# Main loop reordered, scores and values on row tiles, Newton steps on GpSimd, third attention in halves on column tiles

### What is the reference?

```python
xn = layernorm(x)                                  # (2, 2048, 128)
# 1. Nystrom attention: 16 heads of 8, 64 landmarks, full float32
attn1 = softmax(q @ k_l.T); attn2 = softmax(q_l @ k_l.T)
attn3 = softmax(q_l @ k.T)                         # "third attention": 64 landmarks x 2048 keys a head
att = (attn1 @ (pinv(attn2, 6) @ (attn3 @ v))) @ Wout + bout
# 2. six layers on xn: 16 heads of 64, local windows of 32
for i in range(6):
    q, k, v = split(shift_tokens(x) @ Wqkv[i])     # shift: half the features come from the token before
    q, k = rotate(l2norm(q) * qs), rotate(l2norm(k) * ks)
    sim = q_window @ k_window_and_previous.T * 8   # 32 x 64 a window and head, masked
    x = softmax(sim) @ v_windows @ Wo[i] + x
    hg = layernorm(shift_tokens(x)) @ W1[i] + b1[i]
    x = (a * gelu(gate)) @ W2[i] + b2[i] + x       # a, gate = split(hg)
return x_input + att + x
```

### What was edited?

Third attention: the 2048 scores are made, reduced to a maximum and exponentiated in two halves of 1024, with the two maxima and the two sums combined by small operations. TensorE does the first half of the next pair's scores, then two transposes of this pair, then the second half. The products with `v` put four key blocks on four column tiles of 32 (`bank[6][32 * i:32 * i + 32]`), each with the 32 columns of a group of heads; a matrix `pick` sums the four partial results in the product that transposed them before.

Main loop: scores take the two heads of a pair as separate products, each on 64 rows and 32 columns; values take each head on its 64 rows and 64 columns. `qb` and `pT` lose their zeros, and each is copied out of PSUM by one full copy in place of two half-height ones. A new `wo` load puts the heads in the matching order. The Newton steps of both norms and the floor on the sums of squares go from VectorE to GpSimd. The rotation's `rs` is written with its halves swapped, so that GpSimd adds it to `rc` in one operation in place of two. All blocks of a step are put in a new order on every engine: residual add at lag 5 (was 6), GpSimd's product of `e` with `rden` at lag 3 (was 2), the value half of the feed-forward at lag 8 (was 7).

```diff
 # weights
-            sp.dma_start(wo_sb[:, :, :], wo[layer, :, :, :]).then_inc(wo_in, 16)
+            for x in range(2):
+                for h in range(2):
+                    sp.dma_start(wo_sb[rows(x), h:HEADS // 2:2, :], wo[layer, rows(h), x:HEADS // 2:2, :]).then_inc(wo_in, 16)
...
 # third attention, TensorE (new functions, and the step)
+                        def scores(u, half):
+                            after(pe, b_e, 2 * (u.g - 1) + half)
...
+                            for c in (2 * half, 2 * half + 1):
...
+                            last.then_inc(b_s, 1)
+                        def products(u, j):
...
+                            for i in range(4):
+                                last = nc.tensor.matmul(
+                                    bank[6][32 * i:32 * i + 32, 0:P], vt[:, 4 * j + i, u.n // 2 * 32:u.n // 2 * 32 + 32],
+                                    p3T[:, j % 2, i * P:(i + 1) * P], start=(j == 0), stop=(j == 3))
...
+                                scores(u, 0)
+                            u = at(1)
+                            if u:
+                                transposes(u, 0)
+                                transposes(u, 1)
+                            u = at(0)
+                            if u:
+                                scores(u, 1)
...
-                                        last = nc.tensor.matmul(
-                                            bank[6][0:2 * NDH, 0:P], vt[:, n, u.n * 2 * NDH:(u.n + 1) * 2 * NDH],
-                                            p3T[:, j % 2, i * P:(i + 1) * P], start=(n == 0), stop=(n == BT - 1))
...
+                                products(u, 0)
+                                transposes(u, 2)
+                                products(u, 1)
+                                transposes(u, 3)
+                                products(u, 2)
+                                products(u, 3)
...
 # main loop, GpSimd
+                            nc.gpsimd.tensor_tensor(r1[:, :], r0[:, h, :], r0[:, h, :], ALU.mult).then_inc(nt_sq, 1)
...
+                            nc.gpsimd.tensor_tensor(r2[:, :], r1[:, :], ss[:, h, :], ALU.mult).then_inc(nt_half, 1)
...
+                            nc.gpsimd.tensor_scalar(r1[:, :], r2[:, :], -0.5 * R_SCALE ** 2, 1.5, ALU.mult, ALU.add).then_inc(nt_sum, 1)
...
+                            nc.gpsimd.tensor_tensor(r[:, h, :], r1[:, :], r0[:, h, :], ALU.mult).then_inc(r_ready, 1)
...
+                            whole = rc[:, u.half, 0, :, :, :].rearrange("p h f d -> p (h f d)")
+                            nc.gpsimd.tensor_tensor(whole, whole, rs[:, u.half, 0, :, :, :].rearrange("p h f d -> p (h f d)"), ALU.add)\
...
+                            nc.gpsimd.tensor_scalar(ss[:, u.half, :], ss0[:, :], 1e-24, None, ALU.max).then_inc(ss_ready, 1)
...
 # main loop, ScalarE
-                            for hp in range(2):
-                                last = nc.scalar.copy(qb[rows(hp), :, :, hp, :],
-                                                      bT[rows(hp), :].rearrange("p (c w q) -> p c w q", c=UP, w=WINS))
+                            nc.scalar.copy(qb[:, :, :], bT[:, :].rearrange("p (c q) -> p c q", c=UP)).then_inc(qb_ready, 1)
...
+                            nc.scalar.copy(pT[:, u.half, :, :], bX[:, :].rearrange("p (i j) -> p i j", i=4)).then_inc(pT_ready, 1)
...
 # main loop, TensorE
-                                    last = nc.tensor.matmul(
-                                        bS[rows(w % 2), i:i + 2 * WIN], qb[:, c, w, :, :].rearrange("p a q -> p (a q)"),
-                                        kb[:, u.half, c, w * WIN:w * WIN + 2 * WIN], start=False, stop=True, skip_group_check=True)
+                                    for a in range(2):
+                                        at_row = (w % 2 * 2 + a) * WIN
+                                        last = nc.tensor.matmul(
+                                            bS[at_row:at_row + WIN, i:i + 2 * WIN], qb[rows(a), c, w * WIN:(w + 1) * WIN],
+                                            kb[rows(a), u.half, c, w * WIN:w * WIN + 2 * WIN], start=False, stop=True, skip_group_check=True)
...
-                                        last = nc.tensor.matmul(
-                                            by_pair[rows(h), a, :, w, :], v2[:, u.slot, w, u.half, a * 2 + h, :],
-                                            pT[:, u.half, a * 2 + w // 2, w % 2 * 2 + h, :, :], start=True, stop=True)
+                                        j = (w % 2 * 2 + h) * WIN
+                                        for x in range(2):
+                                            last = nc.tensor.matmul(
+                                                by_head[rows(x), a, h, w, :], v2[rows(x), u.slot, w, u.half, a * 2 + h, :],
+                                                pT[rows(x), u.half, a * 2 + w // 2, j:j + WIN], start=True, stop=True)
```

More of the change, by code:

```diff
@@ L570, in step @@
                             if u:
-                                for j in (0, 1):
-                                    copy_transposed(act, nc.scalar.copy, u.g, j)
+                                for j in range(3):
+                                    after(act, b_tr, 4 * u.g + j)
+                                    after(act, b_u, 4 * u.g + j - 2)
+                                    nc.scalar.copy(p3T[:, j % 2, :], bank[4 + j % 2][:, :]).then_inc(b_pT_act, 1)
                             u = at(0)
@@ L615, in step @@
                                 after(pe, b_zT, u.g - 1)
[L617 to L623, removed]
@@ L904, in step @@
                         if u:
-                            for k, used in enumerate((q_used, k_used)):
-                                after(pool, used, u.g)
-                                for hf in range(2):
-                                    dst = rc[:, u.half, k, :, hf * HALF:(hf + 1) * HALF]
-                                    last = nc.gpsimd.tensor_tensor(dst, dst, rs[:, u.half, k, :, (1 - hf) * HALF:(2 - hf) * HALF], ALU.add)
-                            last.then_inc(rot_ready, 1)
@@ L940, in step @@
                             nc.scalar.preload_act_table_set("natural_log_exp_and_others")
-                        t = own(2)
-                        if t is not None:
-                            after(act, d_o, t)
-                            after(act, d_y, t - 1)
-                            nc.scalar.copy(oTa[:, :], bT[:, 0:P]).then_inc(d_oT, 1)
+                        u = at(0)
+                        if u:
+                            for layer in range(1, DEPTH):
+                                s = u.g - 2 * FIRST[layer - 1]
+                                c = slice((s - 1) * PIECE, s * PIECE)
+                                if 1 <= s <= PIECES:
+                                    act.wait_ge(w_in[(s - 1) % 2], 16 * (PIECES // 2 * layer + (s - 1) // 2 + 1))
+                                    for read in (q_mm, k_mm, v_mm):
+                                        after(act, read, final_unit(layer - 2))
+                                    nc.scalar.copy(wqkv_hi[:, layer % 2, c], stage[:, (s - 1) % 2, :]).then_inc(w_high, 1)
                         u = at(0)
@@ L977, in step @@
-                        u = at(7)
-                        if u and u.half == 1:
-                            after(act, f2_tr, u.n)
-                            after(act, f2_val, u.n - 1)
-                            nc.scalar.activation(xnT[:, :], bF[:, P:2 * P], ACT.Identity,
-                                                 scale=par[:, u.layer, B_G:B_G + 1], bias=par[:, u.layer, B_B:B_B + 1]).then_inc(f2_xT, 1)
-                        u = at(3)
-                        if u:
-                            after(act, pT_mm, u.g)
-                            after(act, av_mm, u.g - 2)
-                            for x in range(2):
-                                last = nc.scalar.copy(pT[rows(x), u.half, :, :, x, :], bX[rows(x), :].rearrange("p (i j q) -> p i j q", i=4, j=4))
-                            last.then_inc(pT_ready, 1)
@@ L1035, in step @@
                             nc.scalar.copy(vtok[:, u.slot, :, u.half, :, :], bA[0][:, :].rearrange("p (x c d) -> p x c d", x=2, d=DH)).then_inc(v_raw, 1)
+                        u = at(1)
+                        if u:
+                            after(act, halo_ready, u.g)
+                            after(act, kT_mm, u.g)
+                            nc.scalar.copy(kb[:, u.half, :, WIN:WIN + P], bT[:, :].rearrange("p (c q) -> p c q", c=UP)).then_inc(kb_ready, 1)
                         u = at(0)
@@ L1088, in step @@
                             nc.vector.tensor_reduce(sm[:, u.half, :], s_view, AX.X, ALU.max).then_inc(max_done, 1)
+                        u = at(6)
+                        if u and u.half == 1:
+                            after(dve, f1_mm, u.n)
+                            after(dve, f1_mv, u.n - 2)
+                            nc.vector.bn_stats(stats[:, u.slot, :], bF[:, 0:P]).then_inc(f1_stat, 1)
```

(164 more changed lines are left out.)

407 lines of the change are left out of this document (182 added, 225 removed).

### Where does the old version spend its time?

The page is one execution under the profiler, slowest core; times in us unless marked ns, Lnnn a source line. Parts: engine busy times, 40 slices in busy tenths (PEclk is TensorE's granted clock), DMA queues, the critical chain, the costliest instruction groups (busy, mean ns, idle before and its releaser), DMA issues. The chain is left out here.

```text
span 793.9 us, 22633 instructions; the slowest of 8 cores (788.9 to 793.9 us)
## 1 busy us (share of the span) xinstructions
PE 697.9 (88%) x8198; PEld 560.4 (71%) x8198; DVE 662.8 (83%) x1473; ACT 591.1 (74%) x1248; POOL 476.4 (60%) x580
## 2 busy tenths in 40 slices
PE   0789999978998998999999999999999989999984
PEld 0467768846777777777777777777777777777774
DVE  4744444589999999999999999999999999999873
ACT  1723333358888898889998899988999888888754
POOL 0410005379976777787777777777777866666210
PEclk9979999979999999999999999999999999999998
DMA  7400001024222333233342333333232322322100
GB/s 179 81 1 1 1 1 56 4 64 111 68 73 55 85 84 106 58 92 92 87 115 60 90 93 93 82 81 81 69 113 62 82 55 55 85 62 74 33 1 17
DMA packets 41470, 53.59 MB, mean 68 GB/s; under 512 B 12948, under 2 KB 19090, under 8 KB 41362
## 3 DMA queue, kind: packets, MB, share of 16 engines
q1 hardware_dynamic: 41362, 52.17, 25.5%
HBM read 19.31 MB, written 0.33 MB: 25 GB/s over the span
## 5 line engine op out<-in xcount | busy, mean ns | idle before, releaser
L910 POOL TENSOR_TENSOR rc<-rc,rs 128x256 f32<-128x256 f32 x248 | 174.2, 729 | 66.7 <-DVE rs L1131 66.7
L887 POOL TENSOR_TENSOR qkn<-rc,r 128x512 f32<-128x512 f32 x124 | 126.8, 1043 | 32.1 <-DVE r L1215 32.1
L1232 PE MATMUL psum<-wqkv_hi,xs_hi 128*128 128x512 f32 x186 | 87.6, 471 | 15.8 <-DVE rs L1131 11.8
L923 POOL TENSOR_TENSOR e<-e,rden 128x512 f32<-128x512 f32 x62 | 64.7, 1043 | 42.5 <-DVE rden L1183 42.4
L1131 DVE TENSOR_TENSOR rc<-psum,tab 128x512 f32<-128x512 f32 x124 | 84.8, 684 | 5.3 <-issue 3.3
L1131 DVE TENSOR_TENSOR rs<-psum,tab 128x512 f32<-128x512 f32 x124 | 84.3, 680 | 0.0
L1171 DVE TENSOR_REDUCE ss<-sq 128x16 f32<-128x1024 f32 x62 | 74.9, 1208 | 0.0
L1234 PE MATMUL psum<-wqkv_hi,xs_lo 128*128 128x512 f32 x186 | 74.8, 402 | 0.0
L1255 PEld LDWEIGHTS psum<-kb,qb 128*64 128x64 f32 x1984 | 62.9, 138 | 16.9 <-issue 16.9
L1233 PE MATMUL psum<-wqkv_lo,xs_hi 128*128 128x512 f32 x186 | 74.7, 402 | 0.0
L989 ACT COPY pT<-psum 64x512 f32<-64x512 f32 x124 | 71.6, 577 | 1.5
(11 more groups left out here) (189 smaller groups left out, 1749.1 us busy)
## 6 DMA issues: line engine op xcount, KB each, us to landing
v<-vtok SPq DMA_DIRECT2D x186, 128.0 KB, 2.4
stage<-in_L_ffn_Wqkv SPq DMA_DIRECT2D x36, 256.0 KB, 2.9
v<-vtok SPq DMA_DIRECT2D x124, 64.0 KB, 2.0
wo_sb<-in_L_ffn_Wo SPq DMA_DIRECT2D x6, 512.0 KB, 4.3
w_sb<-in_L_ffn_W SPq DMA_DIRECT2D x6, 341.0 KB, 3.8
xtok<-in_hidden SPq DMA_DIRECT2D x2, 512.0 KB, 5.9
consts<-in_constants SPq DMA_DIRECT2D x1, 849.0 KB, 12.0
w_sb<-in_L_ffn_W SPq DMA_DIRECT2D x6, 128.0 KB
```

The source lines that it names most:

```text
L887: nc.gpsimd.tensor_tensor(qkn[:, k, :, :], rc[:, u.half, k, :, :], r[:, u.half, k * UH:(k + 1) * UH].unsqueeze(2).broadcast_to([P, UH, DH] ...
L910: last = nc.gpsimd.tensor_tensor(dst, dst, rs[:, u.half, k, :, (1 - hf) * HALF:(2 - hf) * HALF], ALU.add)
L1232: nc.tensor.matmul(out_bank, xs_hi[:, u.slot, :], wqkv_hi[:, lb, c], start=True, stop=False)
```

### How long did it take before?

| | us |
|---|---|
| the profiled execution's own time | 796.01 |
| its span (slowest core; the cores took 788.9 to 793.9) | 793.9 |
| TensorE busy (matmul) | 697.9 |
| TensorE weight loads busy | 560.4 |
| VectorE busy | 662.8 |
| ScalarE busy | 591.1 |
| GpSimd busy | 476.4 |
| mean granted TensorE clock of that core | 0.982 |

### Faster or slower?

The kernel now needs 2.0% more time.

The changed kernel took 812.24 us (median of 4, 811.89 to 813.18). Its ratio to the kernel before is 1.0198, 95% interval [1.0164, 1.0232]: slower, by almost exactly 2%; whether it is more or less than 2% the interval leaves open. The ratio rests on the runs of the kernel before at 795.22 and 798.02 us and leaves out its two slow ones, 810.11 and 818.77 us, so the median of 810.11 us given for it is no measure of it.

A forecast was written before the change was run, and what follows sets the result against it. The prediction took VectorE to bind before and TensorE after the change. From the profiled 796 us, the loop adds 30 and the third attention gives 15 back: 811 us, range 772 to 846.

The forecast's parts named there:

- slower by over 2%: Whole kernel: outcome given chance 0.40, beside 0.30 for within 2% and 0.30 for faster by over 2%.
- the loop's +30 us: Main loop of 62 units: 9.9 us a unit, 0.4 us more, 25 us up to 45; entered as +30.
- the third attention's -15: Third attention: fewer product costs and maximum and exponential overlapping the scores in halves give 15 us back over 8 pairs.
- TensorE would bind: Main loop: TensorE binds in place of VectorE, its 8.6 us of work a unit becoming 9.4 to 10.2 us.
- halving the moving columns saves nothing: Loop's scores and values: twice the instructions at half the moving columns save nothing; values about 1.9 us, 0.8 more.
- the middle taken for the scores: Loop's scores: with 32 weight columns, between no more and 0.8 us more a unit than about 1.15 us.
- TensorE's whole work: Main loop: TensorE's real work of 8.6 us a unit becomes 9.4 to 10.2 us.
- a few tenths of a microsecond a unit: Main loop: TensorE's waiting, added to its 9.4 to 10.2 us of work, for 9.9 us a unit.
- fall to a quarter: Third attention's products: 16 instructions take 1.92 us; column tiles should need about a quarter.
- A pair of heads: Third attention: a pair of 9.4 us becomes about 7.5, over 8 pairs.
- GpSimd was sized right: Main loop: GpSimd rises from 7.3 to about 8.5 us; merged adds save about 0.8, six small operations cost 0.2 to 0.35 each.
- row tiles that overlap in all four quarters: Main loop, faster case: weight loads overlap too, TensorE keeps 8.6 us, a unit takes 9.0 us; about 750 us in all.

### Why the total was right and the sum was not

The forecast was 811 us, from 796 + 30 - 15, with 40% for slower by over 2%; the runs gave 812.24 us and a ratio of 1.0198. That the total was met is luck, as errors cancelled: the loop's +30 us were measured as +3.1 on the slowest cores and as nothing on the median core, the third attention's -15 as -22.7, and the stretch from the last projection to the end, which the forecast put at nothing, gave +36.7. Against the median of 810.11 us given for the kernel before, the forecast amounted to no change at all, which the ratio refutes.

**The main cause, which the forecast did not have.** The changed kernel is slower because the blocks of the core's own first attention were moved to the end of every engine's step. Its five tiles are worked on after the last unit's projections, and there they form a serial chain. With these blocks alone put back, the changed kernel took 783.65 us in place of 812.24, ratio 0.9854 [0.9826, 0.9881]; with the same move alone made in the kernel before, that took 827.88 us in place of 794.94, ratio 1.0408. From the last projection to the end the time went from 67.7 to 104.4 us. TensorE waited 14.1 us there for a copy that stood behind the next tile's exponential (putting the copy first, and nothing else, gave 9.3 us back on the kernel's time and 14.3 us on the median core). Granted the lower clock for part of the tail (0.77 in the mean, 0.96 before), it took 3.2 to 3.8 us for products that take 2.05 us at 2.4 GHz: 7 us over five tiles. Well over a third of what the move costs is such slower work and not waiting: made in the kernel before, it raised TensorE's idle time in the tail by 20 us and its busy time, for the same products, by 12; put back in the changed kernel, it lowered them by 14 and 15. The forecast looked only at the middle of the loop and at the third attention, and treated the order of the blocks as if it could only remove waits. The tail filled 68 us of the profile before, and the diff moved ten blocks in it.

**The loop was forecast to go from 9.5 to 9.9 us a unit and did not slow.** Between the softmax maxima of the 11th and the 56th unit (260.0 to 684.8 us before, 241.7 to 664.2 us after) a unit took 9.44 us before and 9.39 us after. That TensorE would bind was right (195 of 200 us busy). That halving the moving columns saves nothing was right too: the values went from 1.15 to 2.06 us a unit (forecast 1.9). Too high was the middle taken for the scores, up to 0.8 us more: with 32 weight columns they went from 1.15 to 1.10 us. And TensorE's whole work rose by less than the values' share: by 30 us over the loop (517.1 to 547.1 us busy), or 0.5 us a unit, where the forecast had 0.8 to 1.6; what took back the rest was not found. The waits fell at the same time, from about 49 to 22 us, where the forecast added a few tenths of a microsecond a unit for them. The sum used 30 us for this term, of a stated 25 to 45, though its own 0.4 us a unit gives 25.

The values on row tiles are nevertheless a real cost, the second beside the tail: with them alone put back the kernel took 790.23 us, ratio 0.9922, 22.0 us less than the changed kernel, 19 of it in the loop. The loop is then 16 us shorter than that of the kernel before (549.7 against 565.8 us): that much the rest of the change gained there, and the values spent it.

**The third attention was forecast at 15 us and gave 22.7.** The overlap held: the maximum of one half runs under the scores of the other. The products did not fall to a quarter: over all 256 of them TensorE was busy for 13.6 us in place of 32.1, 0.42 of it. A pair of heads was forecast at 7.5 us from 9.4 and takes 7.07: the VectorE copies of the transposed probabilities, one a pair, start at 52.45, 59.51, 66.58 us and so on. The first products also start 6.3 us sooner (49.4 in place of 55.7 us), and the last pair, with no scores to be made beside it, is shorter.

**GpSimd was sized right, by two errors.** It was forecast to rise by 1.2 us a unit and rose by 1.15 (429.3 to 500.8 us busy over the 62 units). Its small operations cost 0.19 to 0.34 us each, 1.5 us a unit in all where the forecast had 2.0, but an add of two full 128x512 operands costs 1.28 us, not the 1.04 us of a product with a broadcast operand, so that merging four adds of 729 ns into two saved 0.36 us a unit and not 0.8. At 178 of 200 us it does not bind; with the values' products back as before it is as full as TensorE (186 and 184 of 200).

The way to a faster kernel that was named, row tiles that overlap in all four quarters, is true of the scores and false of the values. The changed kernel would be faster than the one before with either cause taken away: by 1.5% with the moved blocks put back, by 0.8% with the values put back. Both together were not tried.

### What carries over to other kernels?

In a software pipeline whose steps change kind at the end, a new order of blocks must be judged in the drain as well as in the steady state: a block moved to the end of every engine's step loses the work that hid its chain. Before a product is split over row tiles, compare its weight columns: splitting the contraction doubles the number of weight loads, and here it cost nothing only where the weights of each part were narrower too. When several terms are forecast, check that the stretches they stand for add up to the whole span; here 68 us of it belonged to none.

### What did the runs show of the hardware that was not expected?

The pace of these small products went with the columns of their weights, not with the number of instructions or the rows. TensorE's busy weight loads over their count give 31 ns for the values' 64 columns on 64 rows (122.2 us for 3968) and 15 ns for the scores' 32 columns on 64 rows (58.8 us for 3968); 64 columns on 128 rows took 32 ns before (62.9 us for 1984).

```profile
L1373 PEld LDWEIGHTS psum<-pT,v 64*64 64x64 f32 x3968 | 122.2, 136 | 10.7 <-issue 10.6
...
L1299 PEld LDWEIGHTS psum<-kb,qb 64*32 64x32 f32 x3968 | 58.8, 108 | 17.4 <-issue 17.4
```

The Trainium skill, page "TensorE: Matmul & The Clock Gate", section "Step-by-step: what each phase is for", says that a weight load's time scales with its columns and not with its rows; the trace agrees. The Trainium skill, page "TensorEngine Tiling (Array Packing)", section "Key Properties", says that different tiles can load weights and multiply in parallel. The products did overlap, since the scores' products of 64 moving columns cost 17 ns each (68.9 us busy for 3968) where an undivided product of 128 moving columns costs 137 ns (68.0 us for 496), so about 68 ns for 64, an estimate; for the loads of the values on two diagonal tiles the trace shows no overlap, at 31 ns each in a row, and there the measurement decides.

The clock of TensorE went with the chain: with the own blocks late it was 0.81 (kernel before) and 0.77 (changed kernel) in the tail, with them early 0.96 in both, so a wait was paid for twice here, once as idle time and once in the slower products after it. It did not follow the waits alone: with the copy put ahead of the exponential all eight cores had the same waits for it (5.5 us) and 24 to 25 us of idle time in the tail, and the clock was 0.78 on one core and 0.83 to 0.87 on the others. What set it there is open.
